# Loads of a grouped-norm, sign and depthwise-convolution kernel issued as three transfers by partitions

**Profile.** How to read it: one execution, slowest core, us unless ns; L and a number is a source line. 1 busy time by engine, 2 the same in 40 slices (tenths; PEclk the granted TensorE clock), 3 DMA queues, 4 the chain that set the end, 5 groups by cost and what they waited for, 6 DMA issues and landing times.

```text
span 1509.9 us, 32179 instructions
## 1 busy us (share of the span) xinstructions
PE 828.4 (55%) x12800; PEld 797.3 (53%) x12800; DVE 867.1 (57%) x1062; ACT 530.1 (35%) x1281; POOL 4.2 (0%) x18
## 2 busy tenths in 40 slices
PE   0794466536565644764455656447653656464570
PEld 0784366536465544664455646447653556463570
DVE  6894466436664645664656636556643666264670
ACT  0562334413343323343233424224441334243340
POOL 1000000000000000000000000000000000000000
PEclk9996778757876777786678858777866787577885
DMA  9999999999999999999999999999999999999999
GB/s 224 237 264 277 279 264 282 280 282 283 270 291 278 274 275 282 277 290 272 276 279 270 291 273 290 284 268 282 285 282 274 281 264 279 268 271 276 282 268 250
DMA packets 807521, 414.20 MB, mean 274 GB/s; under 512 B 4236, under 2 KB 807052, under 8 KB 807388
## 3 DMA queue, kind: packets, MB, share of 16 engines
q1 hardware_dynamic: 807388, 412.09, 110.4%
HBM read 206.55 MB, written 205.52 MB: 273 GB/s over the span
## 4 chain that ended last, share of the span: by engine, by line
DMA 55%; SPq 32%; PE 5%; issue 3%; DVE 2%; ACT 0%; DVEq 0%; ACTq 0%
DMA out_dram<-slots 52%; SPq L102 20%; SPq L106 12%; PE conv L231 4%; DMA slots<-x_dram 4%; DVE slots L291 1%; DVE signs L280 1%; SPq L132 1%; ACT unread L183 0%; PE averages L209 0%; DVE bands L249 0%; SPq L140 0%; DVEq L43 0%; SPq L111 0%; ACT stats L175 0%
## 5 line engine op out<-in xcount | busy, mean ns | idle before, releaser
L231 PE MATMUL conv<-signs,bands 112*128 112x112 fp8e4 x12288 | 792.8, 228 | 63.7 <-issue 36.9
L231 PEld LDWEIGHTS conv<-signs,bands 112*128 112x128 fp8e4 x12288 | 749.2, 106 | 87.5 <-issue 76.3
L183 ACT ACTIVATE unread<-slots 112x896 uint8<-112x896 f32 x512 | 481.7, 942 | 576.0 <-DMA slots<-x_dram 576.0
L280 DVE TENSOR_SCALAR signs<-slots,stats 112x896 fp8e4<-112x896 f32 x512 | 348.6, 681 | 493.1 <-ACT stats L175 492.8
L291 DVE TENSOR_TENSOR slots<-slots,conv 112x896 f32<-112x896 f32 x512 | 554.0, 1082 | 97.5 <-PE conv L231 96.8
L209 PE MATMUL averages<-stats,averager 112*112 112x2 f32 x512 | 92.5, 250 | 576.4 <-ACT unread L183 542.1
L209 PEld LDWEIGHTS averages<-stats,averager 112*112 112x112 f32 x512 | 81.7, 204 | 583.5 <-ACT unread L183 510.1
L175 ACT COPY stats<-averages 112x2 f32<-112x2 f32 x256 | 41.0, 160 | 356.1 <-PE averages L209 356.1
L183 ACT ACTIVATION_READ_ACCUMULATOR unread<-slots 112x1 f32 x512 | 95.8, 187 | 0.0
L273 DVE TENSOR_TENSOR bands<-mask,pattern 112x672 uint32<-112x672 uint32 x32 | 25.9, 850 | 0.0
L252 DVE TENSOR_SCALAR bands<-bands 112x6144 f32<-112x6144 f32 x1 | 3.4, 3360 | 10.7 <-DMA bands<-kern_dram 10.7
(11 more groups left out here) (5 smaller groups left out, 0.5 us busy)
## 6 DMA issues: line engine op xcount, KB each, us to landing
slots<-x_dram SPq DMA_DIRECT2D x128, 1568.0 KB, 14.3
out_dram<-slots SPq DMA_DIRECT2D x128, 1568.0 KB, 14.3
bands<-kern_dram SPq DMA_DIRECT2D x6, 126.0 KB
bands<-kern_dram SPq DMA_DIRECT2D x2, 84.0 KB
bands<-kern_dram SPq DMA_DIRECT2D x2, 42.0 KB
```

The costliest lines, as they stand in the source:

```text
L183: nc.scalar.activation(unread[:, g % 2, :, :], slots[:, slot, :, g * GC:(g + 1) * GC], ACT.Copy, accum_out=stats[:, slot, g:g + 1]).then_i ...
L231: product = nc.tensor.matmul(sums_to[:, c, 0:W], bands[:, at:at + FULL], signs[:, g % SIGN_BUFS, c // QC, dw:dw + W, c % QC], start=dw == ...
L280: nc.vector.tensor_scalar(signs[:, g % SIGN_BUFS, :, 1:W + 1, :], slots[:, slot, :, g * GC:(g + 1) * GC].rearrange("p w (q c) -> p q w c", ...
```

**Timings so far.**

| | before |
|---|---|
| median of 3 runs | 1506.51 us (1504.19 to 1522.09) |
| profiled execution, its own time | 1511.64 us |
| span in the profile | 1509.9 us |
| VectorE busy | 867.1 us (57%) |
| TensorE matmul busy | 828.4 us (55%) |
| ScalarE busy | 530.1 us (35%) |
| HBM read, written | 206.55 MB, 205.52 MB: 273 GB/s over the span |
| DMA packets | 807521, of which 807052 under 2 KB |
| mean granted clock of TensorE | 0.758 |

**Reference program.**

```python
def _gn(v, G=32, eps=1e-5):
    B_, H_, W_, C_ = v.shape
    g = v.reshape(B_, H_, W_, G, C_ // G)
    m = jnp.mean(g, axis=(1, 2, 4), keepdims=True)
    s = jnp.var(g, axis=(1, 2, 4), keepdims=True)
    return ((g - m) / jnp.sqrt(s + eps)).reshape(v.shape)
...
xq, kq = ste_sign(_gn(x)), ste_sign(kernel)
out = conv_general_dilated(xq, kq.reshape(3, 3, 1, 256), strides (1, 1), 'SAME', feature_group_count=256)
x = x + out
```

**Modification.** Each load piece, one transfer of all 112 partitions before, is issued as three transfers: partitions 32 to 95, then 0 to 31, then 96 to 111. Each adds 16 to the slot's semaphore, so ScalarE waits for three times the count. Stores stay as they are.

```diff
+BELTS = ((32, 96), (0, 32), (96, H))
...
             def load(u, slot, j):
-                sp.dma_start(slots[:, slot, j * CW:(j + 1) * CW, :],
-                             dram_chunk(x, u, j)).then_inc(loaded[slot], 16)
+                src = dram_chunk(x, u, j)
+                for first, end in BELTS:
+                    sp.dma_start(slots[first:end, slot, j * CW:(j + 1) * CW, :],
+                                 src[first:end]).then_inc(loaded[slot], 16)
...
             def unit_sums(u, slot, round_, after_first=True):
-                act.wait_ge(loaded[slot], 16 * CHUNKS * (round_ + 1))
+                act.wait_ge(loaded[slot], 16 * CHUNKS * len(BELTS) * (round_ + 1))
```

**After the run.** Slower: a run takes 8.6% more time than it did.

| | before | after |
|---|---|---|
| median time | 1506.22 us | 1639.73 us |
| ratio, 95% interval | | 1.0861 (1.0796 to 1.0926) |
| profiled execution, its own time | 1511.64 us | 1639.77 us |
| span in the profile | 1509.9 us | 1638.0 us |
| DMA over the span | 273 GB/s | 252 GB/s |

The account below looks back on a forecast made before the run. The prediction took the transfers to bound the kernel: 1506.5 us plus 35 us, a fifth of 54 us for added transfers and 120 us for the narrow last belt, gives about 1541 us, range 1450 to 1610.

Parts of the forecast that it names:

- The transfers bound the kernel: In steady work the core's DMA moves 281 GB/s at share 1.12, so only the load and store stream's rate matters.
- Extra transfers: At the load issues, 256 added transfers at the sequencer's shortest step of 0.21 us: 54 us if all is exposed.
- The narrow last belt: Last 16 partitions of each load may run at half rate: 0.94 us more, 120 us over 128 loads if nothing hides it.
- The step that failed: Over all loads, a fifth of 54 and 120 us taken as the likeliest exposed cost: 35 us.
- the two terms: In the load stream, 54 us for 256 added transfers and 120 us for the last 16 partitions' half rate.
- The rival: Partitions 32 to 95 of each load save 64 us, small belts hide behind stores: 1443 us; faster by over 2%: 0.24.

**Why the change made the kernel slower, and where the prediction failed.**

The main cause: what a load costs depends on which partitions each of its transfers fills, and the belts make that worse than one transfer of all 112 partitions. Loads alone ran at 241 GB/s before and at 214 GB/s after, 6.66 and 7.50 us a piece. That this is the cause and not the number of transfers was shown with seven transfers of 16 partitions each. With strided partitions the kernel took 1532 us, with neighbouring ones 2251 us, at the same count and sizes. That it lies on the side of the partitions was shown for these sevenths by filling strided partitions from neighbouring rows of memory: 1539 us. The number of transfers explains the small rest: three transfers cut by columns, each over all partitions, cost 1.4% (0.6 to 2.2), about 21 of the 133.5 us.

Inside the changed kernel the loads run at three rates that return with every load. Six short stretches of its trace with loads alone, each taken inside one rate, for two loads (start:end, length, busy of TensorE, its weight loads, VectorE, ScalarE and GpSimd, TensorE's clock, DMA share, GB/s):

```profile
31.50:34.00 2.50, 0.00 (x0) 0.00 (x0) 2.50 (x5) 0.00 (x0) 0.00 (x0) 1.00 1.19 290
34.50:36.50 2.00, 0.00 (x0) 0.00 (x0) 2.00 (x4) 0.00 (x0) 0.00 (x0) 1.00 1.21 199
37.00:38.00 1.00, 0.00 (x0) 0.00 (x0) 1.00 (x2) 0.00 (x0) 0.00 (x0) 1.00 1.29 95
39.00:41.50 2.50, 0.00 (x0) 0.00 (x0) 0.22 (x1) 1.65 (x3) 0.00 (x0) 1.00 1.20 290
42.00:44.00 2.00, 0.47 (x2) 0.39 (x2) 1.22 (x2) 1.49 (x4) 0.00 (x0) 1.00 1.21 200
44.50:45.50 1.00, 0.91 (x8) 0.91 (x9) 0.07 (x1) 0.38 (x3) 0.00 (x0) 1.00 1.28 98
```

The packets don't name their partitions, but the order and the bytes fit the belts 32 to 95, 0 to 31 and 96 to 111. As an estimate, the wide belt of 0.918 MB takes 3.2 us at 290 GB/s, where 241 would give 3.8: 0.6 us gained. The middle belt of 0.459 MB takes 2.3 instead of 1.9 us: 0.4 lost. The rest of the 7.50 us leaves 2.0 us for the last belt of 0.229 MB, instead of 0.95: 1.1 lost.

The Trainium skill, SBUF — State Buffer, Door 1, gives each partition one of 16 ports by its number, with 4 ports and an asymptote of about 109 GB/s for partitions 0 to 15. The trace agrees: loads in blocks of 16 neighbouring partitions ran at 110 GB/s. By the same section of the Trainium skill 32 to 95 reach all 16 ports and 0 to 63 only 8. The trace and the runs agree in direction: the stretches put down to 32 to 95 ran at 290 GB/s; with a wide belt of 0 to 63, followed by 64 to 95 and 96 to 111, the kernel took 1811 us, and with the change's belts 1640 us. That partitions 32 apart share a port was not isolated by any run.

Point by point:

- The transfers bound the kernel, and only their rate matters: right. Busy times stayed (VectorE 867.1 and 866.9 us), and ScalarE's wait for loads grew by 132.9 us, as the time did.
- Extra transfers were sized at 54 us if all were exposed, from the sequencer's shortest step of 0.21 us. Measured 21 us for 256 of them (three transfers by columns) and 24 us for 768 (seven strided ones). The price of one is thus not fixed: 0.08 us in one case and 0.03 us in the other, within intervals that overlap.
- The narrow last belt was said to run at half the rate of loads alone. Measured for a row of such belts: 110 of 241 GB/s, 0.46, and 95 to 98 GB/s in the change's own stretches. The 0.94 us a load put down for it were about right: 1.1 by the estimate above.
- The step that failed: only a fifth of the two terms (the transfers and the last belt) was taken as exposed, on the ground that mixing with stores hides most of it, so 35 us were forecast and 133.5 us measured. The ground was that mixed work runs at 281 GB/s and loads alone at 244. But a mixed stretch with higher throughput doesn't show that a slower load is hidden by the stores beside it. Loads and stores share one queue here (412.11 MB on q1, reads and writes together), and in steady work a pair of load and store grew from 11.5 to 12.6 us, at least as much as the load did alone (0.84 us). The table below shows this over all runs: the growth of a load with no stores beside it, times 128, is nearly the whole loss.
- A term was missing: the sum had no price for the belt of 0 to 31. In the change it loses some 0.4 us a load by the estimate above, about 50 us in all, and where it was the only small belt, beside 32 to 111, the kernel lost 147 us.
- The rival, that the belt of 32 to 95 gains 64 us and the small belts hide behind stores, was right in its first half. The stretches that fit the wide belt ran at 290 GB/s with loads alone, a gain of some 0.6 us a load where the rival had 0.50; what didn't hold is that the small belts hide. Cutting 0 to 95 into 32 to 95 and 0 to 31 beside the last belt took the kernel from 1764 to 1640 us. Before that cut the trace shows two levels of rate with loads alone, 217 to 219 GB/s (35.5 to 40 and 44 to 49 us) and 91 to 95 (41.5 to 43.5 and 50.5 to 52.5 us): the last belt was as slow, and the transfer of 96 partitions stayed below the 241 of the uncut load. So a price for each belt by itself was the wrong form: the belt of 16 alone cost 254 us and that of 32 alone 147 us, where both with the wide belt cost 133.5 us.

| load pieces cut as | loads alone, GB/s | us a piece | growth x 128, us | loss measured, us |
|---|---|---|---|---|
| one transfer (before) | 241 | 6.66 | | |
| seven of 16, strided | 237 | 6.78 | 14 | 24 |
| the same, memory rows in order | 232 | 6.92 | 33 | 34 |
| three by columns | 229 | 7.01 | 45 | 21 |
| 32-95, 0-31, 96-111 (the change) | 214 | 7.50 | 108 | 133.5 |
| 32-111, 0-31 | 201 | 7.99 | 170 | 147 |
| 0-95, 96-111 | 183 | 8.77 | 270 | 254 |
| 0-63, 64-95, 96-111 | 175 | 9.17 | 322 | 302 |
| seven of 16, neighbours | 110 | 14.60 | 1016 | 746 |

The losses are the ratio less one times the kernel before of the same comparison, or the difference of times where there was one execution; for the change it is the difference of the medians (130 us by its ratio). From the change down the order is the same in both columns; the three layouts above it lie too close to be ordered. Only the slowest kernel loses clearly less than its loads alone say, a quarter less. Its pair in steady work, 3211 / 184 = 17.5 us, grew by 5.9 us where its load alone grew by 7.9, so there stores do hide a part.

What stays open: which partitions disturb which was not measured, nor what holds a packet up, and stores were not cut, so nothing is known here of their side.

**What to carry to other kernels.**

When a transfer of many partitions is cut, cut it along the free dimension (the columns within a partition) or into strided partitions: that cost 1.4 to 1.6% here. Cuts into groups of neighbouring partitions cost 8.6 to 50%, and which groups decided how much. Before trusting that other traffic hides a slower load in a kernel that its transfers bound, look at a stretch where loads run alone: its rate, times the number of loads, came within some 25 us of the loss in all but the slowest layout. Don't read the DMA share or the sequencer's share of the chain as the rate; read the GB/s.

**What the runs showed of the hardware that was not expected.**

- A DMA share that stays high while the bytes fall: 1.20 at 241 GB/s and 1.25 at 110 GB/s with loads alone. A run of 512 bytes took about 41 ns of an engine in one case and 93 in the other, by an estimate from these numbers.
- More transfers are cheap in this stream: 896 of 224 KB over strided partitions, in place of 128 of 1568 KB, cost 24 us, 0.03 us for each one more.
- Prices of belts that don't add: one small belt alone cost 254 or 147 us, both with the wide belt of 32 to 95 cost 133.5 us.
- A belt that beats the uncut transfer: 290 GB/s in the stretches that fit partitions 32 to 95, and 241 for all 112 in one transfer.
- The place of equal widths: 64, 32 and 16 partitions cost 8.6% in one set of places and 20% in another.
